# Three bank pairs in the first expert loop, and linear attention entered from inside that loop

**Profiler page.** One profiled execution on the slowest core, in us unless ns is written; L12 is line 12 of the kernel. 1 busy time (PEld: TensorE's weight loads), 2 busy tenths in 40 slices (PEclk: granted clock), 3 DMA queues, 4 the chain that ended last, 5 costly groups with the idle time before them and its releaser, 6 DMA issues.

```text
span 497.1 us, 8261 instructions
## 1 busy us (share of the span) xinstructions
PE 437.7 (88%) x2662; PEld 337.6 (68%) x2662; DVE 342.6 (69%) x977; ACT 308.2 (62%) x605; POOL 134.9 (27%) x204
## 2 busy tenths in 40 slices
PE   1899899978985996589998888999999999999994
PEld 1567677756633875467777656787878787878783
DVE  3466777678687575567778856767767676868663
ACT  1577686532364531336565477778787877787881
POOL 7292300222013000236464521222222222222222
PEclk9999999999997999769999999999999999999998
DMA  8214451000310000001111011011120202020201
GB/s 293 79 32 134 133 155 31 9 1 1 127 44 1 1 0 1 0 22 33 34 33 23 12 28 59 13 74 44 42 72 15 86 0 85 0 85 2 86 0 42
DMA packets 14053, 24.03 MB, mean 48 GB/s; under 512 B 4000, under 2 KB 10784, under 8 KB 12608
## 3 DMA queue, kind: packets, MB, share of 16 engines
q1 hardware_dynamic: 13584, 22.71, 14.4%
q10 hardware_dynamic: 432, 0.85, 0.5%
HBM read 19.29 MB, written 0.59 MB: 40 GB/s over the span
## 4 chain that ended last, share of the span: by engine, by line
PE 37%; issue 7%; DVE 6%; POOL 3%; ACT 2%; POOLq 0%; DVEq 0%
PE ps L1699 5%; PE ps L1735 4%; PE ps L1737 4%; PE ps L1736 4%; PE ps L1701 4%; PE ps L1700 4%; DVE masked L919 2%; POOL xnT L498 2%; PE ps L1402 2%; PE ps L1359 2%; PE ps L1676 1%; PE ps L1369 1%; DVE odif L954 1%; ACT bigr L770 1%; PE ps L1414 1%
## 5 line engine op out<-in xcount | busy, mean ns | idle before, releaser
L1193 DVE TENSOR_TENSOR bigr<-ps,bigr 128x512 fp32r<-128x512 f32 x128 | 86.1, 688 | 51.6 <-ACT ps L771 51.6
L770 ACT ACTIVATE bigr<-ps,b 128x512 fp32r<-128x512 f32 x128 | 89.8, 702 | 32.5 <-PE ps L1701 32.5
L623 ACT ACTIVATE big<-ps 128x512 f32<-128x512 f32 (+1 forms) x128 | 68.9, 549 | 48.7 <-PE ps L1369 47.1
L771 ACT ACTIVATE ps<-ps,b 128x512 f32<-128x512 f32 x128 | 86.6, 677 | 0.0
L498 POOL TENSOR_TENSOR xnT<-xnT,big 128x512 f32<-128x512 f32 x32 | 41.4, 1294 | 148.7 <-DVE big L1201 148.7
L1359 PE MATMUL ps<-bigr,qk 128*128 128x256 f32 (+1 forms) x256 | 63.1, 333 | 7.4 <-DVE nmax L926 2.8
L1359 PEld LDWEIGHTS ps<-bigr,qk 128*128 128x128 f32 x256 | 40.8, 198 | 21.2 <-issue 11.8
L1699 PE MATMUL ps<-k1hi,w1hi 128*128 128x512 f32 x128 | 52.7, 412 | 2.7 <-DVE bigr L1193 2.3
L926 DVE TENSOR_REDUCE nmax<-ps 128x2 f32<-128x512 f32 x64 | 42.7, 688 | 17.3 <-PE ps L1359 16.8
L1735 PE MATMUL ps<-bigr,w2hi 128*128 128x512 f32 x128 | 51.1, 399 | 0.0
L1701 PE MATMUL ps<-k1lo,w1hi 128*128 128x512 f32 x128 | 50.6, 395 | 0.0
(11 more groups left out here) (194 smaller groups left out, 805.2 us busy)
## 6 DMA issues: line engine op xcount, KB each, us to landing
big<-gates SPq DMA_DIRECT2D x8, 1024.0 KB, 4.7
bigr<-qk SPq DMA_DIRECT2D x112, 32.0 KB, 1.8
wi<-in_wi SPq DMA_DIRECT2D x4, 512.0 KB, 4.3
wo<-in_wo SPq DMA_DIRECT2D x4, 512.0 KB, 4.4
big<-in_sel SPq DMA_DIRECT2D x1, 1024.0 KB, 8.7
wo<-in_w SPq DMA_DIRECT2D x1, 1024.0 KB, 4.7
wi<-in_w SPq DMA_DIRECT2D x1, 1024.0 KB, 7.3
x<-in_x SPq DMA_DIRECT2D x1, 512.0 KB, 4.5
```

Source lines behind the costliest of these rows:

```text
L623: act.activation(prob[:, h % 8, c], ps[:, 2 + h % 2, c], ACT.Exp, scale=DH ** -0.5).then_inc(s(L + "_exp"), 1)
L770: act.activation(ghi[:, u % 2, c, :], ps[:, c, :], ACT.Gelu_apprx_tanh, bias=b1[:, u % E1, c:c + 1])
L771: act.activation(ps[:, c, :], ps[:, c, :], ACT.Gelu_apprx_tanh, bias=b1[:, u % E1, c:c + 1]).then_inc(s("ff1_gel"), 1)
L1193: v.tensor_tensor(glo[:, u % 2, c, :], ps[:, c, :], ghi[:, u % 2, c, :].bitcast(f32), ALU.subtract).then_inc(s("ff1_glo"), 1)
```

**Starting point.**

| what | value |
|---|---|
| median of three runs | 501.22 us |
| the profiled execution | 498.79 us, span 497.1 us |
| PE busy | 437.7 us (88%) |
| DVE busy | 342.6 us (69%) |
| ACT busy | 308.2 us (62%) |
| POOL busy | 134.9 us (27%) |
| chain that ended last | PE 37%, issue 7%, DVE 6%, POOL 3%, ACT 2% |

**Computes.**

```
# layer 0, expert block: gates of the top 2 of 8 experts, both weights linear
y = zeros_like(xt)
for e in range(8):
    y = y + gates[:, e:e + 1] * ((xt @ w_in[e].T) @ w_out[e].T)
x = x + y
# layer 1, attention: x = x + attn(layernorm(x))
q, k, v = query @ Wq + bq, query @ Wk + bk, query @ Wv + bv
q, k = softmax over the 8 features of each of 16 heads
comp_q, comp_k = 1 - q, 1 - k
feat(x) = concat(x * sin, x * cos)
branch(qf, kf) = qf @ (kf^T v) / max(qf . sum(kf), 1e-6)
out = (branch(feat(q), feat(k)) + branch(feat(comp_q), feat(comp_k))) @ Wo + bo
```

**Patch.** The expert loop takes turns among three pairs of banks. VectorE takes the statistics of the first half one tile earlier (after its share of tile 4) and normalises that half inside the loop, after its share of tile 6. The first projection waits for tile 6 to be read, no longer for tile 7. The normalisation of the second half and the split of the context keys move behind the first projection's VectorE work. ScalarE's four last weight roundings move in between the attention's first steps, and the output bias is added by GpSimd (POOL) in four parts, each after a batch's projection is read, and no longer in one.

```
@@ gpsimd
-            pool.wait_ge(s("ln_xn"), ln("at1", NT) + NT)
-            pool.tensor_tensor(x[:, :, :], x[:, :, :], bo1[:, :].unsqueeze(1).broadcast_to([P, NT, D]), ALU.add
-                               ).then_inc(s("at1_bo"), 1)
+            for b in range(B):
+                pool.wait_ge(s("at1_sub"), b + 1)
+                if b == 1:
+                    pool.wait_ge(s("ln_xn"), ln("at1", NT) + NT)
+                xb = x[:, TPB * b:TPB * b + TPB, :]
+                pool.tensor_tensor(xb, xb, bo1[:, :].unsqueeze(1).broadcast_to([P, TPB, D]), ALU.add
+                                   ).then_inc(s("at1_bo"), 1)
@@ scalar
-                    act.activation(prod[:, n % 4, e, :], ps[:, 2 * (n % 2), e * D:e * D + D], ACT.Copy,
+                    act.activation(prod[:, n % 4, e, :], ps[:, 2 * (n % 3), e * D:e * D + D], ACT.Copy,
...
-            for e in range(2, E1):
-                for side in range(2):
-                    rounded_weights(e, side)
...
             evacuate_xnT("at1", 0, QT)
+            rounded_weights(2, 0)
+            rounded_weights(2, 1)
             turned_values(0)
+            rounded_weights(3, 0)
+            exponentials(0)
             evacuate_xnT("at1", 1, QT + 1)
-            exponentials(0)
+            rounded_weights(3, 1)
             turned_values(1)
@@ vector
-                return v.scalar_tensor_tensor(both, ps[:, 2 * (n % 2) + 1, j * D:j * D + D],
+                return v.scalar_tensor_tensor(both, ps[:, 2 * (n % 3) + 1, j * D:j * D + D],
...
-                if n == NT // 2 + 1:
+                if n == NT // 2:
                     dve.wait_ge(s("ff0_red"), NT // 2)
                     ln_stats("at1", 0)
+                if n == NT // 2 + 2:
+                    ln_normalise("at1", 0)
...
             ln_stats("at1", 1)
-            ln_normalise("at1", 0)
-            ln_normalise("at1", 1)
-            k1_rest()
...
             project(0)
+            ln_normalise("at1", 1)
+            k1_rest(0)
             normalise(0)
+            k1_rest(1)
             project(1)
...
-            dve.wait_ge(s("at1_bo"), 1)
+            dve.wait_ge(s("at1_bo"), B)
@@ tensor
-                if n >= 2:
-                    pe.wait_ge(s("ff0_pa"), E0 // 2 * (n - 1))
-                    pe.wait_ge(s("ff0_pd"), n - 1)
+                if n >= 3:
+                    pe.wait_ge(s("ff0_pa"), E0 // 2 * (n - 2))
+                    pe.wait_ge(s("ff0_pd"), n - 2)
...
-                    last = pe.matmul(ps[:, 2 * (n % 2) + k, :], xnT[:, n * P:n * P + P], we0[:, 4 * k:4 * k + 4, :],
+                    last = pe.matmul(ps[:, 2 * (n % 3) + k, :], xnT[:, n * P:n * P + P], we0[:, 4 * k:4 * k + 4, :],
...
             def qkv_tiles(b):
                 if b == 0:
-                    pe.wait_ge(s("ff0_pa"), E0 // 2 * NT)
-                    pe.wait_ge(s("ff0_pd"), NT)
+                    pe.wait_ge(s("ff0_pa"), E0 // 2 * (NT - 1))
+                    pe.wait_ge(s("ff0_pd"), NT - 1)
```

More of the change, by code:

```diff
@@ L1052, in _, with k1_rest @@
                     weighted(n, 3).then_inc(s("ff0_pd"), 1)
-                if n == NT // 2 + 1:
+                if n == NT // 2:
                     dve.wait_ge(s("ff0_red"), NT // 2)
                     ln_stats("at1", 0)
[L1057 to L1062, removed]
+                if n == NT // 2 + 2:
+                    ln_normalise("at1", 0)
+            def k1_rest(hf):
+                c = slice(hf * HALF, hf * HALF + HALF)
+                dve.wait_ge(s("ctx_hi"), hf + 1)
+                v.tensor_tensor(k1lo[:, c], ps[:, 6 + hf, :], k1hi[:, c].bitcast(f32), ALU.subtract
+                                ).then_inc(s("ctx_lo"), 1)
             dve.wait_ge(s("ff0_red"), NT)
             ln_stats("at1", 1)
-            ln_normalise("at1", 0)
-            ln_normalise("at1", 1)
-            k1_rest()
             dve.wait_ge(s("ld_at1"), 8 * 16)
```

**Predicted.** The prediction took one serial chain behind the expert loop, from first-half normalisation to second projection, to set the order. Starting the second projection near 157.0 instead of 161.71 saved about 4.7 us, giving 496.5 us, range 493.5 to 499.8.

**Outcome.** Faster: a run takes 1.1% less time than it did.

The changed kernel took 493.77 us, the median of four runs (493.69 to 495.52), against 499.88 us (497.89 to 503.16) for the kernel before in the same comparison. The ratio is 0.9886, with a 95% interval of 0.9845 to 0.9927. The runs of the kernel before come in two groups (in the next comparison 21 of 31 lay between 497.67 and 498.81 us and ten between 501.19 and 502.73), so against the lower group the change is worth about 4 us and not 6. The two traces give 497.1 and 492.0 us of span, 5.1 us. The forecast was 496.5 us (493.5 to 499.8).

The account below looks back on a forecast made before the run.

Parts of the forecast that it names:

- faster by over 1%: Outcome for the whole kernel's time, given chance 0.43, beside 0.53 for within 1% and 0.04 for slower by over 1%.
- The loop: Expert loop: third pair removes two of VectorE's 0.77 us gaps; its share of tile 6 ends near 147.6 instead of 149.1.
- The clock at the first projection: First projection, behind the loop: starts about 150.1 and should run at 2.4 GHz, since TensorE no longer idles long before it.
- the forecast of 153.0 for the read: VectorE ends loop and statistics near 153.0, some 0.4 us earlier, and reads the first projection from then, before 159.58.
- The second projection: Behind the second half's normalisation (154.5), transposes (156.2) and copy (156.9): starts near 157.0 against 161.71, about 4.7 us gained.
- the four bias parts off the chain: Output bias in the attention: its four parts run on GpSimd, off the chain; no size given.
- The other side: Both projections: moved work delays them, TensorE falls to 1.2 GHz, 2.8 us lost each, 502 us; only the second slow, 499.

**Why the prediction was right, and which of its steps failed.**

**The main cause.** The forecast was 496.5 us, 4.7 us less than the 501.22 us of the kernel before that it started from. The kernel took 493.77 us, near the lower end of the stated range (493.5 to 499.8), and the kernel before took 499.88 in the same comparison: 6.1 us less in the median and 5.1 in the two traces. So the forecast was 2.7 us too high, 1.3 us by its starting value and 1.4 us by the gain, and "faster by over 1%", which it gave 0.43, came about by little (1.1%, with an interval from 0.7 to 1.6%). The gain comes from entering linear attention inside the expert loop: the first half is normalised after tile 6 and not behind the whole loop. From the gates to the second batch's turned queries the kernel before took 37.15 us and the changed one 31.71. With only that normalisation put back behind the loop it took 36.14 us, 4.4 of the 5.4 us gone, and the time was that of the kernel before (499.41 us, ratio 1.0002). The third pair of banks alone gave 1.0 us there and nothing that could be measured in the time (ratio 0.9988); beside the entry it gave 1.4 us.

**The loop: right.** The prediction let the third pair remove two gaps of 0.77 us, so that VectorE's share of tile 6 ends near 147.6 us. It ended at 147.0, of which 0.3 us come from gates that were ready 0.3 us earlier. VectorE's time in the loop without the moved normalisation (1.11 us) fell from 17.57 to 15.75 us.

**The clock at the first projection: wrong, and hidden.** The prediction had TensorE at 2.4 GHz there, as it would no longer idle for long ahead. It stood twice all the same, 0.90 us for the normalised tiles and 0.84 us for ScalarE's copy, with light transposes between, and from 149.4 us the granted clock was 0.50 (1.2 GHz) for over 3 us. The projection took 3.75 us until VectorE could read it, nearly as long as before (3.86). This cost 0.78 us only, since VectorE was itself not done until 152.33. The prediction had VectorE's own work end at 153.0, 0.7 us too late, and the slow projection at no cost; the two errors cancelled, and by that luck the forecast of 153.0 for the read came out (153.10 measured). With the two gaps filled by products that nobody reads the clock stayed at 1.00 and VectorE read at 152.33. The Trainium skill, in "TensorE: Matmul & The Clock Gate", Part 1, says that a hardware monitor sets TensorE's clock by how busy it was recently. The traces agree: this fall came with the gaps and not without them. The Trainium skill says there too that the monitor's window runs freely and doesn't start anew with the kernel. That would fit falls that come and go with the same gaps, but no run here shows it.

**The second projection: the step that failed.** The prediction made it wait for the second half to be normalised (154.5 us), transposed (156.2) and copied out, and start at 157.0 us. The second half came nearly when forecast (normalised from 154.44, transposed by 156.34), but the projection does not need it: the second batch is tiles 2 and 3, which belong to the first half, and the wait in the code is for the first half's columns alone. The trace shows it: the projection started at 156.18 us, and ScalarE's copy of the second half only at 156.38. What held it was the order of TensorE's own program, in which the second half's transposes stand ahead. It started 5.5 us earlier than before (161.71) and not 4.7. That is the term of the sum that was too small. One thing took from it: the prediction had the four bias parts off the chain, but the first ran on GpSimd at 154.60 us for 0.75 us, right beside the normalisation of the second half, and one of the four normalisations took 749 ns and not 335. TensorE stood 0.33 us for it between the second half's transposes. So up to 0.4 us of the start may be owed to the bias; no run moved it away.

**What was given back.** At the output projection the changed kernel was 5.8 us ahead (194.22 against 199.98). Its clock fell at 193.8 us, 0.4 us before that product started, where in the kernel before it fell 0.5 us behind the start: to VectorE's first read it took 2.18 us and not 1.77. With 0.25 us more in the query projection behind it the lead was 5.1 us, and 5.1 us it was at the end.

**The other side.** The forecast gave 502 us if both projections were slow, 2.8 us for each. The first one was, but the cost of a slow projection is only the part that outlasts VectorE, 0.8 us here. With the early gaps filled the second one was slow instead, and the second batch's turned queries came 1.05 us later. A larger danger was elsewhere, and the prediction had no term for it: whether a gap of 1.47 us in the last batch, the same in every version, brings a fall of the clock. In the traces it did in the changed kernel without its third pair (the entry alone), in the kernel before with three pairs (the third pair alone), with the normalisation put back behind the loop and with the two gaps ahead of the first projection filled (20.7 us for a stretch of 19.1), and it did not in the kernel before or the changed one. When that gap was filled with two products that nobody reads in the kernel with the entry alone, the fall was gone, and the time went from 497.17 to 494.90 us. So the whole change beats the sum of its timed parts (0.1% for the pairs, 0.4% for the entry, 1.1% together) in the main because both parts alone ran into a fall that the whole one misses: in the traces the parts alone gave -0.5 and 1.5 us and the whole 5.1, and the two falls are 3.2 of the 4.1 us between. What the parts do up to the second batch nearly adds up (0.97 and 4.01 against 5.44 us).

**What stays open.** The timed median moved by 1.0 us more than the traces. Of 31 later runs of the kernel before, the ten that took 501.19 to 502.73 us had a mean granted clock of 0.960 to 0.964, and the 21 that took 497.67 to 498.81 us one of 0.970 to 0.976. So more half clock goes with the longer runs, but none of them was traced, and where the clock fell in them is not known. Whether a gap brings a fall was read from one trace of each kernel, and why the same gap brings one in some versions only was not found. Behind the output projection the kernel with the entry alone lost another 1.5 us against the kernel before, along with a longer half-clock stretch, which was not tested. And how much of the 5.4 us is owed, beside the early normalisation, to deferring the second normalisation and the key split was not measured by itself; without the early normalisation they gave nothing (36.14 us against 36.18 with the third pair alone).

**What to carry to other kernels.**

When a serial chain starts behind a loop, look for the first link that needs only part of the loop's result, and issue it from inside, so that the chain on the other engines runs beside the tail of the loop. Read from the wait's own index which tiles a consumer needs, since a batch can lie wholly in the half that is already done. Judge a small part of a change by a trace mark close behind it and not only by the total time, as a fall of TensorE's clock far behind it can eat or double a gain of 1 to 2 us.

**What the runs showed of the hardware.**

- TensorE's granted clock fell from 1.00 to 0.50 without an idle time over 1.5 us: behind gaps of 0.90 and 0.84 us with four transposes between, and behind gaps of 0.42 and 1.47 us with two transposes between. The same last pair of gaps brought no fall in the kernel before and in the changed one.
- Filling gaps is no sure gain: with 128x512 products in the two early gaps, the fall moved 6.4 us on, to the next projection (496.31 us against 493.77); with 128x512 and 128x256 in the late gap, it went away (497.17 to 494.90 us).
- One such fall in a stretch bound by TensorE cost 1.6 us; at the first projection, where VectorE was nearly the limit, it cost 0.8 us.
- Four normalisations of 128x128 took 1.52 us on VectorE with the bias addition running on GpSimd at 154.60 us for 0.75 us (one of them took 749 ns, the others 335), and 1.11 us without it. That the two are cause and effect was not tried.
